# Attention fed by a transposed copy of x, centred keys and values, router logits from rows that are not normalised, edge scores moved between the two mixtures

## The edit

Host code hands in x a second time, transposed (`xt`, 1 MB), loaded into `xn` before each piece of x. The keys and values have their mean over the 256 rows subtracted, so neither the layernorm of x nor the mean of the scores has to be computed: what remains is one factor per row, taken from the mean square of the centred scores and a floor from the variance of x. TensorE makes centred scores and scores times gamma in one matmul of 512 columns. The router weights have their mean subtracted, so that logits come from the turned new x itself, and the factor is put on the difference of the two best. Scaling of scores by gamma on GpSimd goes. The matmuls and tanh of the edges move from the head to after the last step of mixture 0, and their last scaling from GpSimd to VectorE.

```diff
             for b in range(B):
+                sp.dma_start(xT_all[:, b].rearrange("p k n -> p (k n)"), xt_t[:, b]).then_inc(xt_here[b], 16)
                 sp.dma_start(xs[:, 2 * b:2 * b + 2, :], x_t[:, 2 * b:2 * b + 2, :]).then_inc(x_here[b], 16)
             sp.dma_start(router_sb[:], router).then_inc(router_here, 16)
...
+            rstd(0, s_var, s_rstd, fs)
+            for b in range(1, B):
+                rstd(b, s_var, s_rstd, fs)
+                rstd(b - 1, mix[0].var, mix[0].rstd)
+                if b >= 2:
+                    store_rows(b - 2)
             rstd(B - 1, mix[0].var, mix[0].rstd)
-            store_rows(2)
-            store_rows(3)
+            store_rows(B - 2)
+            store_rows(B - 1)
...
+            def square(b):
+                act.wait_ge(sim_done, 2 * b + 2)
+                for i in (2 * b, 2 * b + 1):
+                    nc.scalar.activation(psum[SCORES[i % 4]][:, 0:N], psum[SCORES[i % 4]][:, 0:N], ACT.Square,
+                                         accum_out=squares[:, i:i + 1]).then_inc(s_squared, 1)
...
+            copy_kv(0)
+            centre_keys(0)
+            centre_keys(1)
+            copy_oT(0)
+            copy_kv(1)
+            centre_keys(2)
+            centre_keys(3)
+            copy_oT(1)
+            square(0)
...
+            copy_oT(2)
+            square(1)
+            copy_oT(3)
+            exps(0)
+            square(2)
+            copy_xnTs0(0)
+            exps(1)
             norm_rows(mix[0], 0)
+            square(3)
+            copy_xnTs0(1)
             exps(2)
-            norm_scores(3)
-            copy_xnTs0(0)
             norm_rows(mix[0], 1)
+            copy_xnTs0(2)
             exps(3)
-            copy_xnTs0(1)
             norm_rows(mix[0], 2)
-            copy_xnTs0(2)
+            copy_xnTs0(3)
             norm_rows(mix[0], 3)
...
             route_exps(mix[0])
-            edge_tanh(0)
-            edge_tanh(1)
...
             steps(step0, m.S)
...
+            act.wait_ge(si_done, 1)
+            nc.scalar.activation(half_si[:], psum[2][:, 0:NT], ACT.Copy, scale=0.5).then_inc(si_copied, 1)
+            edge_tanh(0)
+            edge_tanh(1)
...
+            floors(0)
+            key_means(0)
+            key_means(1)
+            dve.wait_ge(router_mean, 1)
+            dve.wait_ge(router_here, 16)
+            nc.vector.tensor_tensor(router_sb[:], router_sb[:],
+                                    psum[0][:, 0:E0 + E1].unsqueeze(1).to_broadcast([P, KH, E0 + E1]),
+                                    ALU.add).then_inc(router_ready, 1)
...
+            def score_norm(b):
+
+                tiles = (2 * b, 2 * b + 1)
+                dve.wait_ge(s_rstd, b + 1)
+                for i in tiles:
+                    nc.vector.scalar_tensor_tensor(
+                        out=z[:, i % 4, :], in0=psum[SCORES[i % 4]][:, N:2 * N], scalar=fs[:, i:i + 1],
+                        in1=vec_sb[:, V_BETA:V_BETA + N], op0=ALU.mult, op1=ALU.add).then_inc(z_made, 1)
+                for i in tiles:
+                    dve.wait_ge(z_made, i + 1)
+                    last = did(nc.vector.tensor_reduce(out=mx[:, i:i + 1], in_=z[:, i % 4, :], axis=X, op=ALU.max))
...
-            dve.wait_ge(edge_ready, NT)
+            dve.wait_ge(edge_c_ready, 1)
+            for i in range(NT):
+                dve.wait_ge(edge_th, i + 1)
+                nc.vector.tensor_scalar(edge[:, i, :], edge[:, i, :], edge_c[:, 0:1], edge_c[:, 0:1],
+                                        ALU.mult, ALU.add).then_inc(edge_ready, 1)
             second(0)
             second(1)
...
+            keys_of(0)
+            keys_of(1)
+            pe.wait_ge(ones_ready, 1)
+            pe.wait_ge(router_here, 16)
+            for k in range(KH):
+                last = mm(psum[0][:, 0:E0 + E1], ones, router_sb[:, k, :], start=(k == 0), stop=(k == KH - 1))
+            last.then_inc(router_mean, 1)
+            pe.wait_ge(const_here, 16)
+            values(0)
+            values(1)
...
             attend(0)
+            pe.wait_ge(router_ready, 1)
+            score(0)
             attend(1)
-            score(0)
-            turn_p(3)
             score(1)
             attend(2)
-            keys(1)
...
+            attend(3)
+            score(2)
+            turn_pair(0)
+            score(3)
+            pe.wait_ge(oT_copied, B)
+            turn_pair(1)
+            turn_pair(2)
+            turn_pair(3)
             pe.wait_ge(constb_here, 16)
             ranks(mix[0])
-            edges(0)
-            edges(1)
-            pe.wait_ge(si_copied, 1)
             inverse(mix[0])
...
+            for i in range(NT):
+                last = mm(psum[2][:, i:i + 1], ctx_all[:, i * P:(i + 1) * P], wi, start=True, stop=True)
+            last.then_inc(si_done, 1)
+            edges(0)
+            edges(1)
             pe.wait_ge(mix[0].y_copied, S0)
+            pe.wait_ge(edge_th, NT)
             turn_xn(m1, 0)
```

More of the change, by code:

```diff
@@ L77, with build @@
 NEVER = -3.0e38
-def build(nc, x, small, vecs, router, const_f, const_h, gu0, wd0, gu1, wd1, out):
+def build(nc, x, xt, small, vecs, router, const_f, const_h, gu0, wd0, gu1, wd1, out):
     fp32, fp16, i32, u32 = mybir.dt.float32, mybir.dt.float16, mybir.dt.int32, mybir.dt.uint32
@@ L110, in build @@
         ch = sb("ch", [P, H_ALL], fp16)
-        gamma16 = sb("gamma16", [P, N])
+        neg_mean = sb("neg_mean", [D, B])
+        key_sum = sb("key_sum", [D, B])
+        floor = sb("floor", [P, NT])
+        squares = sb("squares", [P, NT])
+        fs = sb("fs", [P, NT])
         tg = sb("tg", [P, 4])
@@ L114, in build @@
         lower = sb("lower", [P, 2 * T])
-        kvT = lower[0:D, 0:T]
+        keys = edge[0:D].rearrange("d (b q) n -> d b q n", q=2)
+        xT_all = xn[:].rearrange("p (b k) n -> p b k n", k=KH)
         kv = sb("kv", [P, NT, D])
@@ L121, in build @@
         oT = lower[0:D, T:2 * T].rearrange("p (i n) -> p i n", n=P)
+        ones = lower[:, 0:P]
         z = sb("z", [P, 4, N])
@@ L155, in build @@
         x_here = [sem(f"x_here{i}") for i in range(B)]
+        xt_here = [sem(f"xt_here{i}") for i in range(B)]
         small_here, vec_here, router_here = sem("small_here"), sem("vec_here"), sem("router_here")
@@ L321, in _, with rstd @@
             pool.wait_ge(const_here, 16)
-            def rstd(b, var, ready):
+            def rstd(b, var, ready, power=rs):
                 pool.wait_ge(var, b + 1)
-                nc.gpsimd.tensor_tensor(rs[:, 2 * b:2 * b + 2], ve[:, 2 * b:2 * b + 2], minus_half,
+                nc.gpsimd.tensor_tensor(power[:, 2 * b:2 * b + 2], ve[:, 2 * b:2 * b + 2], minus_half,
                                         ALU.pow).then_inc(ready, 1)
[L329 to L343, removed]
             def store_rows(b):
@@ L387, in exchange @@
                     scatter(m, s)
[L388 to L398, removed]
             ready_to_gather(mix[0])
-            exchange(mix[0], 0, finish_edge)
+            exchange(mix[0], 0)
             def add_first(b):
@@ L451, in _ @@
[L451 to L462, removed]
@@ L468, in exps @@
             def exps(b):
+                act.wait_ge(z_ready, b + 1)
+                since(act, x1_made, 2 * b)
                 for i in (2 * b, 2 * b + 1):
-                    act.wait_ge(z_ready, b + 1)
                     nc.scalar.activation(e[:, i % 2, :], z[:, i % 4, :], ACT.Exp, bias=nmx[:, i:i + 1],
                                          accum_out=sm[:, i:i + 1]).then_inc(exp_done, 1)
[L475 to L479, removed]
@@ L489, in copy_xnT @@
                 act.wait_ge(m.xnT_done, i + 1)
[L490 to L509, removed]
+                bank = 5 - i % 2 if m.n == 0 else i % 2
+                nc.scalar.activation(dst, psum[bank][:, 0:H], ACT.Copy).then_inc(m.xnT_copied, 1)
             def edge_tanh(h):
@@ L687, in rows_of_x @@
                 return xs[:, i, :]
[L689 to L702, removed]
@@ L710, in _, with floors @@
-            nc.vector.tensor_copy(val32[:], cf[:, C_VAL:C_VAL + 2 * NT])
-            def score_bank(i):
-                return psum[SCORES[i % 4]][:, 0:N]
-            def score_stats(b):
-                dve.wait_ge(sim_done, 2 * b + 2)
-                stats(score_bank, b, SIM_EPS, SIM_SCALE * SIM_SCALE, s_var)
+            def floors(b):
+                dve.wait_ge(x_here[b], 16)
+                tiles = (2 * b, 2 * b + 1)
+                ends = [did(nc.vector.bn_stats(st[:, i, :], rows_of_x(i))) for i in tiles]
+                for i, end in zip(tiles, ends):
+                    after(end)
+                    last = did(nc.vector.bn_aggr(mv[:, i, :], st[:, i, :]))
+                after(last)
+                nc.vector.tensor_scalar(floor[:, 2 * b:2 * b + 2], mv[:, 2 * b:2 * b + 2, 1], LN_EPS,
+                                        SIM_EPS / SIM_SCALE ** 2, ALU.add, ALU.mult)
@@ new lines, in key_bank, with key_means, gamma_keys @@
+            def key_bank(h):
```

(171 more changed lines are left out.)

68 lines of the change are left out of this document (31 added, 37 removed).

## The computation

```python
# block 0: attention
kv  = ctx @ W_k.T + b_k                       # 4 x 256 x 64
o   = layernorm(x) @ kv                       # rows of x weigh the 256 values
sim = (o @ kv^T) * 256**-0.5                  # 256 scores per row
sim = (sim - mean) * rsqrt(var + 1e-6) * gamma + beta
x  += tanh(g_xattn[0]) * softmax(sim)
# mixture 0: 8 experts, 688 wide, the best 2 per row
xn  = layernorm(x); logits = xn @ router_w.T
x  += tanh(g_ffn[0]) * sum_k softmax(top2)[k] * expert_k(xn)
# block 1: edges
edge = sigmoid(ctx @ Wi + (ctx @ Wj)^T + b)   # 256 x 256 per batch, from ctx alone
x  += tanh(g_xattn[1]) * (0.6 * edge + 0.4 * layernorm(x))
# mixture 1: 15 experts, 176 wide, the best 2 per row, and one shared expert
```

## Baseline

| | |
|---|---|
| median of 3 runs | 423.38 us |
| the profiled execution, and its span | 425.88 us, span 424.1 us |
| TensorE matmul busy | 348.2 us (82%) |
| VectorE / ScalarE / GpSimd busy | 177.9 / 126.5 / 152.1 us |
| chain that ended last | TensorE 77%, VectorE 9%, DMA 6%, ScalarE 2%, GpSimd 2% |
| granted TensorE clock, mean | 0.945 |

### Its profile

The page is one execution under the profiler, slowest core; times in us unless marked ns, Lnnn a source line. Parts: engine busy times, 40 slices in busy tenths (PEclk is TensorE's granted clock), DMA queues, the critical chain, the costliest instruction groups (busy, mean ns, idle before and its releaser), DMA issues.

```text
span 424.1 us, 5298 instructions
## 1 busy us (share of the span) xinstructions
PE 348.2 (82%) x1518; PEld 255.2 (60%) x1518; DVE 177.9 (42%) x574; ACT 126.5 (30%) x325; POOL 152.1 (36%) x180
## 2 busy tenths in 40 slices
PE   3994584789999999999999999301998899999930
PEld 3452571467777777777777777201965677777720
DVE  4337746133333343243333333089376343343306
ACT  1343622012222222222222222135375243334310
POOL 2125413114332122222211100153068777777530
PEclk9999999999999999999999999955599999999985
DMA  8999998101101151101143781240201233333327
GB/s 268 289 263 281 278 328 228 43 14 37 39 25 39 37 179 43 39 25 36 39 148 97 225 285 34 65 157 26 73 0 26 75 102 111 100 101 100 89 80 266
DMA packets 17602, 49.71 MB, mean 117 GB/s; under 512 B 2776, under 2 KB 6104, under 8 KB 16552
## 3 DMA queue, kind: packets, MB, share of 16 engines
q1 hardware_dynamic: 11784, 33.55, 26.0%
q0 software_dynamic: 5408, 14.95, 12.0%
q10 hardware_dynamic: 384, 0.87, 0.7%
HBM read 39.27 MB, written 10.09 MB: 116 GB/s over the span
## 4 chain that ended last, share of the span: by engine, by line
PE 77%; DVE 9%; DMA 6%; ACT 2%; POOL 2%; issue 2%; SPq 0%; DVEq 0%; ACTq 0%; POOLq 0%
PE bank L1153 26%; PE bank L1135 21%; PE bank L1190 10%; PE bank L1126 5%; PE bank L985 5%; PE bank L1038 3%; DMA wgu<-results 2%; DVE st L678 2%; PE bank L1024 2%; DMA x_in<-rows,route_tok 1%; PE bank L1015 1%; DMA small_sb<-small 1%; DMA results<-y_sb,route_dst 1%; ACT e L472 1%; DVE xs L745 1%
## 5 line engine op out<-in xcount | busy, mean ns | idle before, releaser
L1153 PE MATMUL bank<-wgu,xT 128*128 x368 | 113.4, 462 | 0.7 <-DVE xT L883 0.7
L1135 PE MATMUL bank<-wdn,hT 120*128 (+2 forms) x428 | 102.9, 380 | 3.0 <-ACT hT L567 2.3
L1153 PEld LDWEIGHTS bank<-wgu,xT 128*128 128x128 f32 x368 | 69.7, 195 | 34.5 <-issue 3.6
L360 POOL DMA_INDIRECT x_in<-rows,route_tok x53 | 51.7, 976 | 102.3 <-PE bank L985 78.5
L1135 PEld LDWEIGHTS bank<-wdn,hT 120*128 120x128 f32 (+1 forms) x428 | 77.0, 190 | 14.1 <-issue 3.4
L366 POOL DMA_INDIRECT results<-y_sb,route_dst x53 | 52.4, 989 | 87.4 <-ACT y_sb L580 73.1
L883 DVE COPY xT<-bank 128x256 f32<-128x256 f32 x53 | 22.5, 424 | 72.5 <-PE bank L985 72.5
L556 ACT ACTIVATE th<-bank 128x344 f32<-128x344 f32 x46 | 21.1, 458 | 96.6 <-PE bank L1153 96.6
L863 DVE SCALAR_TENSOR_TENSOR hh<-th,bank 128x344 f32<-128x344 f32 x46 | 23.3, 508 | 61.3 <-ACT th L556 61.3
L1190 PE MATMUL bank<-wgu,xT 128*128 x120 | 40.7, 462 | 1.7 <-DVE xT L883 1.7
L985 PE MATMUL bank<-cf,xn 128*128 128x128 f32 x48 | 15.4, 438 | 26.5 <-ACT xn L485 26.5
(11 more groups left out here) (120 smaller groups left out, 364.1 us busy)
## 6 DMA issues: line engine op xcount, KB each, us to landing
wgu<-gu SPq DMA_DIRECT2D x8, 1376.0 KB, 35.0
wdn<-wd SPq DMA_DIRECT2D x8, 720.0 KB, 38.6
wgu<-gu SPq DMA_DIRECT2D x3, 1408.0 KB, 7.2
wgu<-results SPq DMA_DIRECT2D x8, 512.0 KB, 5.6
wdn<-wd SPq DMA_DIRECT2D x5, 576.0 KB, 8.5
wgu<-gu SPq DMA_DIRECT2D x1, 1056.0 KB, 6.7
xs<-x SPq DMA_DIRECT2D x4, 256.0 KB, 6.2
rows<-xn POOLq DMA_DIRECT2D x4, 256.0 KB, 9.1
```

Of the source, the lines that this page charges most:

```text
L360: nc.gpsimd.indirect_dma_start(out=x_in[:, t % RING, :], out_offset=None, in_=rows, in_offset=bass.IndirectOffsetOnAxis(ap=m.tok[:, t:t + ...
L1135: last = mm(psum[7][:, 0:H], hT[0:m.wide, j * P:(j + 1) * P], wd(j), start=(j == 0), stop=(j == m.chunks - 1))
L1153: last = mm(psum[2 * c + g][:, 0:CH0], xT[:, r, k * P:(k + 1) * P], wgu[:, bass.ds(at + (k * 4 + 2 * c + g) * CH0, CH0)], start=(k == 0), ...
```

## Timing with the edit

Slower: a run takes 1.6% more time than it did.

The kernel after took 429.51 us (median of 10 runs, 428.26 to 430.79), the kernel before 423.55 us in the same comparison: a ratio of 1.0158, 95% interval 1.0135 to 1.0181. Four of the ten runs of the kernel before lay in a slower state (427.3 to 429.4 us) and are left out of the ratio, which therefore gives 6.7 us where the two medians give 6.0 us. So the kernel after is slower by 6 to 7 us; 419 us was predicted, with a range of 412 to 425 us. The profiled execution of after took 431.61 us, its span is 429.8 us. Both profiled executions lie some 2 us above their medians, so spans are compared with spans (429.8 against 424.1 us).

A forecast was written before the change was run, and what follows sets the result against it. It took the head's chain, TensorE matmuls then ScalarE and VectorE alternating, to set the first gathered tile. From 423.4 us, minus 6.5 there and plus 2 between the mixtures, it reached near 419 us, range 412 to 425 us.

The forecast's parts named there:

- the first gathered tile: End of the head: in near 70 us, after stored rows landing near 63 us; 6 to 7 us gained.
- the last logits: Late in the head: estimated at 52 to 53 us instead of 60.2, following the new order through both engines.
- the first scores: In the head: scores begin near 22 us, not 15.7, after the added loads and value matmuls.
- the loads ahead of the router: Start of the head: 1 MB more, about 3.5 us at 280 GB/s, on which TensorE waits before the values.
- twice the value matmuls: Head, TensorE, before the scores: value matmuls double, 3.7 us more by the row of the values.
- The width of the scores: Head, TensorE: scores in matmuls of 512 columns; the prediction states no size for this.
- The rest of the head: From scores to last logits: the new order followed through both engines, scores near 22 us, logits at 52 to 53 us.
- The update of x: Head, VectorE: without gamma products on GpSimd beside it, 0.4 us a tile instead of 0.96 us.
- The step from the head to the first tile: Head to mixture 0: weights are early enough, so what the head saves moves the first mixture as a whole.
- The edges between the mixtures: After TensorE's last step: 3.7 us row terms, 3.6 us edge matmuls, tanh, scaling; done near 279 us, giving back 2 us.
- The rival of the prediction, a clock that falls before the first step: TensorE idle some 10 us: first step or two at 1.2 GHz, some 6 us, ending at 425; slower by over 1% 0.18.

## Review

### Why the prediction was wrong

**The main cause is TensorE's added work ahead of the softmax, on an engine that runs at its lower clock there.** The forecast had the first gathered tile 6.5 us earlier than before, and it came 2.5 us later (78.6 instead of 76.1 us): 9.0 of the 10.5 us between the 419 us predicted and the 429.5 us measured. With only the eight matmuls that subtract the mean from the values left out, the last logits came 6.2 us earlier (60.3 instead of 66.5 us), back to where the kernel before had them; with scores of 256 instead of 512 columns they came 3.4 us earlier. In the head, TensorE's way to the first scores decides. It does not explain the whole slowdown of 6 to 7 us: only 2.5 us of that stand at the first tile, and the rest came later, as told below.

**The step that failed: the first scores were forecast near 22 us and the last logits, 30 us behind them, at 52 to 53 us; the scores came at 26.4 us and the last logits, 40 us behind them, at 66.5 us.** The prediction priced the loads ahead of the router (3.5 us) and twice the value matmuls, and gave no length for a score or for `oT`, though a score had become twice as wide. Three terms were mis-sized.

- The width of the scores was put at nothing that the prediction shows. In my layout behind it, which is not written out there, a pair of scores stood at 1.9 us and a batch of `oT` at 0.95 us: I had read the two entries of the row of the keys (1.90 us before, 512 columns) as two products, and a product in fp32 is two entries in the trace. They took 3.75 us and 1.91 us. The 2 x 1.15 us that a pair of half that width took before should have warned me.
- The values were put at twice the old 3.7 us and took 9.7 us. The short matmuls with the mean alternate with those of the values, and each entry then took 0.31 us, where sixteen entries of one kind in a row took 0.22 us each. With the wait for the router, which ended at 13.2 us, scores started at 26.4 us, not at 22 us. The wait itself was priced about right: with the router loaded first, scores began 2.5 us earlier.
- The rest of the head was laid out as if each engine could go on when its input was there. ScalarE's program has the last exponentials behind the second batch's normalised rows, and they started 4.1 us after their scores were ready, 1.2 us of it for a buffer. With that and one more place changed the last logits came 2.3 us earlier.

**The head did get shorter behind the scores.** From VectorE's first work on the second batch's scores to the last logits it took 33 us before (27.0 to 60.2 us) and 27 us after (39.5 to 66.5 us). The update of x took 0.89 us for two tiles in all four batches; before, it took 1.92 us in two of the four, while GpSimd multiplied by gamma, and 0.88 us in the two others, where GpSimd did not. So the forecast was right about this wait, which is worth some 2 us in all. But that part started 12.4 us later.

**The step from the head to the first tile was wrong in both directions.** The prediction said that the weights come early enough and that what the head saves moves the mixture as a whole. TensorE does not wait for weights, that much is true, but the stores of the rows and the gathers move beside them. Beside the weights the first gather took 6.1 us before and 7.3 us in the kernel without the eight mean matmuls; after the weights it took 2.8 us. So the late head lost 6.3 us and got 3.8 us back: the first tile was in at 78.6 instead of 76.1 us. And with the eight matmuls gone, 6.2 us of earlier logits brought only 1.8 us. Holding the last two experts' weights in that kernel until the first tile was in gave 4.8 us at the first tile and 4.1 us in the time, 423.6 instead of 427.7 us, no more than the kernel before (ratio 0.9985, 0.9956 to 1.0013). The Trainium skill, DMA: Bandwidth & Descriptors, Issuing engines are not separate DMA queues, states that transfers begun by any of the engines run on the same 16 DMA engines and interleave; this pair of runs agrees: the weights are issued by SyncE and the gather by GpSimd, which took 7.28 us beside them and 2.81 us without.

**The edges between the mixtures cost less than the 2 us forecast.** Their tanh and scaling ended at 278.05 us, beside the wait for the results, which were there at 279.4 us. The forecast had them ready 9.2 us after TensorE's last step and they were ready after 6.1 us, because the matmuls were priced by rows of the head: the 16 row terms took 1.8 us, not the 3.7 us counted, and the wide matmuls 1.96 us, not 3.6 us. The granted clock was still 1.00 in this stretch. With the edges back in the head the median fell by 0.65 us, and the trace's read of the results by 0.56 us; the kernel before had meanwhile become 0.9 us slower, so by the ratios the gain could be up to 2.7 us. In the head they cost nothing either: the way from the last logits to the known tokens is 8.5 us with them and without.

**The rival of the prediction, a clock that falls before the first step, names the right quantity and the wrong moment.** TensorE was at the lower level, 1.2 GHz, in nearly the whole head of both kernels, and through most of the first gate product. The wide edge matmuls show it: 3.76 us in the head before, 1.96 us after mixture 0 in the kernel after, at a granted clock of 1.00. In the head after, only a short stretch from about 41 to 45 us was faster (the third pair of scores took 2.54 us, the others 3.75 us). Here are the first three gate products of the kernel before (each 16 matmuls, the first starts after the last idle time of the head), all in stretches where the column of the granted clock says 1.00:

```profile
77.56 7.87 PE L1153 MATMUL bank<-wgu,xT 128*128 x16 [0.67 <-DVE xT L883]
87.94 4.89 PE L1153 MATMUL bank<-wgu,xT 128*128 x16
96.14 4.79 PE L1153 MATMUL bank<-wgu,xT 128*128 x16
```

The first took 7.87 us and the same product in the kernel after 7.52 us, in a stretch shown at 0.50 up to 85 us. Two microseconds of it, before and then after (stretch, its length, busy time of the five engines, granted clock, DMA share, GB/s), hold five entries each, under different clocks:

```profile
80.00:82.00 2.00, 2.00 (x5) 1.28 (x4) 0.00 (x0) 0.00 (x0) 0.00 (x0) 1.00 0.00 0
```

```profile
82.00:84.00 2.00, 2.00 (x5) 1.29 (x4) 0.00 (x0) 0.00 (x0) 0.00 (x0) 0.50 0.21 68
```

So the change lost nothing there, and what it added to the head was paid at the low level. The Trainium skill, TensorE: Matmul & The Clock Gate, What's actually happening, says that "the default state is throttled, and activity releases the throttle"; the durations of both heads agree (7.87 and 7.52 us for the first product, 4.79 us for a later one), and the column that shows 1.00 ahead of the first level it records does not.

**Where the 5.7 us of the two spans went:** 2.5 us at the first tile; 0.4 us back during mixture 0; 0.5 us up to the combination of its results, whose read took 4.26 instead of 3.71 us; 1.5 us in mixture 1, where a gate product took 2.71 instead of 1.45 us and the product behind it 1.14 instead of 0.87 us, in a short stretch at half the granted clock (331 to 335 us); 1.65 us in the last read of results, 8.16 instead of 6.51 us. The last is no property of the change: six variants of the kernel after read in 6.4 to 7.6 us. The low stretch in mixture 1 came in five of the seven traces that hold the change, and neither in the one trace of the kernel before nor in two variants (without the eight mean matmuls, and with the router loaded first).

**What stays open.** The parts other than the last read make 4.1 of the 6 us between the medians; the rest isn't placed, since there is one trace of before and it is 2 us above its median. Why the extra low stretch appears was not tried, nor why the weights move at 282 to 314 GB/s in kernels that load the same bytes in the same order.

### What to carry to other kernels

Taking work off one engine can be worth nothing if what replaces it stands ahead of the point where the others can start: sum the engine that opens the stage first, at the level of the clock that the durations of its own rows show there, and count how many entries one product has in the trace. Before a gain is passed from one stage to the next, look at the transfer between them and at what else is on the DMA engines then; here a gather beside bulk loads took 2.2 to 3.5 times as long (6.1 to 9.8 instead of 2.8 us) and a store of rows 2.7 to 3.4 times (8.7 to 10.9 instead of 3.2 us), and holding back loads that are needed late was worth 4 us.

### What was not expected of the hardware

- The order of the first transfers changed the rate of everything behind them: with the router's 23 KB ahead of x the stretch from 20 to 60 us moved 229 GB/s, with it behind x 314 GB/s, at a busy share of 1.0 both times (275 to 315 GB/s in all other traces), and the kernel took 433.6 instead of 429.5 us. The cause was not found.
- The column of the granted clock says 1.00 in the head of the kernel before, where the first gate product takes 7.87 us instead of 4.79 us. Durations of like matmuls are the safer reading.
- 16 entries of matmuls on one column took 1.84 us after mixture 0, at a granted clock of 1.00, and 3.7 us (twice 1.85) in the head of the kernel before, where wide matmuls too took twice their later time: short matmuls show the clock's level as well.
